# A two-layer graph kernel on one core: the first layer's experts moved in front, into the stage that sorts the edges

## The chip, the core and the metric

The program runs on one core of a Trainium2 chip. A core has a matrix engine (TensorE, PE in the profile, its weight loads PEld), a vector engine (VectorE, DVE), a scalar engine (ScalarE, ACT), GpSimd (POOL), a queue engine (SyncE, SP) and sixteen DMA engines. Every engine works through its own list of instructions in order; they meet at semaphores. The metric is the time of one launch in microseconds on the device.

## What is computed

x holds 128 graphs of 128 nodes with 128 features each. All 16384 nodes go through two layers. A layer is a graph network (added to x) and a mixture of experts (added to x again). Cut to what matters here:

```python
# layer 0: GIN, then experts that are chosen by attention over 524288 random edges
x = x + gin(layernorm(x), adj)                       # silu(rmsnorm(agg @ W1)) @ W2 per graph
xn = layernorm(x)                                    # input of the "edge layer"
scores = layernorm(gat(xn, edge_index)).mean(heads)  # softmax over the edges into each node
w, i = softmax(top_k(scores, 2))
for e in range(4):                                   # the edge layer's experts
    x += gate(i, w, e) * (gelu(xn @ W1[e] + b1[e]) @ W2[e] + b2[e])
# layer 1: attention inside each graph, then 8 experts chosen by a linear gate
x = x + elu(gat_dense(layernorm(x), adj))
xn = layernorm(x)
for e in range(8):
    x += gate1(e) * (gelu(xn @ W1[e] + b1[e]) @ W2[e] + b2[e])
```

The products xn @ W1[e] and the rest of an edge-layer expert depend on xn alone. Only the gate needs the edges.

## The kernel before

A group is four graphs (TB = 4 tiles of 128 nodes, 512 rows); there are 32 groups. x stays in SBUF all the time (`keep_x`). The program has stages that follow each other, each a block of its own: a block begins when every engine has left the one before.

The first stage, `sort_and_gin`, sorts the edge list on DVE with an exchange network (`sort_keys`, L173 to L188) and runs GIN for one group after the other beside it. DVE's list is written out by hand: the sort is cut into five slots per group (`SHARE`), and between the slots stand the small steps of GIN: the bias add of the hidden rows (`front_hb`, L549, four per group), the RMS factors and their diagonals (`front_diag`, L555), the add into x (L560) and the statistics of the next norms (up to L531). Some halves of the sort are turned by PE (`front_b_s`, L342) and copied back by ACT (L431). PE's list per group: aggregate (L358, L359), hidden (L365), turn_hidden (L372), second (L378), turn_adj (L349), turn_x (L385) and project (L391). turn_x needs the normalised rows `front_xn2`, which ACT makes at L436 together with the next group's `front_xn`: eight instructions, four for each. The turned rows go to DRAM (`xt_all`).

After it, `find_blocks` and `edge_tables` prepare the sorted list and the node table. The last stage, `layers`, runs iterations i of one hand-written order on each engine. An iteration treats four blocks of edges (`attend`: a gather by POOL, messages on DVE, two products on PE), and at set distances behind them three groups: m gets the edge layer's four experts, the bias and the norm; t gets the dense attention's second half; f gets the eight experts of layer 1. Before, m = i - 4, t = i - 5, f = i - 6, and the loop runs to i = 37.

An expert is `up` (two products of 128x512, L1410), `gelu` on ACT (L1551), `down` (eight products of 128x128, L1422) and on DVE four instructions that multiply by the gate and add into x (L1768). The products end in two PSUM banks `b_y`, so `down` of a unit waits until DVE has added the unit two before it:

```python
if place[u] > 1:
    last = units[place[u] - 2]
    pe.wait_ge(y_added[last[0]], nth(last))
```

`scores` makes the gates of QUAD groups at once, in iterations with i % QUAD == QUAD - 1, with QUAD = 4; `two_best` ends them. It works on QT = QUAD * TB = 16 node tiles at once with 16 values each, so most of its instructions are 128x256.

In `layers`, f0 to f7 below are the eight adds of group f on DVE, each four instructions of L1768.

Of the kernel before, what the change touches and what calls it, by code (L numbers as in the profile page):

```python
# [190 lines left out]
def sort_and_gin(nc, edge_index, net, bufs, src, dst, x, adj, w, xt_all, keep, nodes):  # L191
# [8 lines left out]
    HK = H // P  # L200
    x_keep, proj_keep = keep["x"], keep["h"]
# [12 lines left out]
    with Scope(nc, "front", "right") as s:  # L214
# [6 lines left out]
        xn2 = s.sb("xn2", [P, TB, P])  # L221
        agg_t = s.sb("agg_t", [P, TB, P])
        hb = s.sb("hb", [P, TB, H])
        unused = s.sb("unused", [P, TB, H], BF16)
# [17 lines left out]
        wg = s.sb("wg", [P, HC])  # L242
        b_s = [s.bank(f"b_s{k}") for k in range(2)]
# [31 lines left out]
        xt_stored = s.sem("xt_stored")  # L275
# [17 lines left out]
        def _(sp):  # L293
# [4 lines left out]

            load(0)
            sp.dma_start(src[:, :], edges[0]).then_inc(loaded, 16)  # L300
            sp.dma_start(dst[:, :], edges[1]).then_inc(loaded, 16)
            for to, what in ((w1[:, :], w["W1"]), (w2[:, :, :], w["W2"].rearrange("(k p) d -> p k d", p=P)),
# [5 lines left out]
                .then_inc(weights, 16)  # L308
            load(1)
            for g in range(groups):  # L310
                if g + 2 < groups:
                    load(g + 2)
                sp.wait_ge(xt_ready, g + 1)
                sp.dma_start(xt_all[g, :, :], flat(xt[:, :, :])).then_inc(xt_stored, 16)
            sp.wait_ge(xt_stored, 16 * groups)

        @block.gpsimd
        def _(pool):
# [5 lines left out]
            pool.wait_ge(weights, 16 * 7)  # L324
# [7 lines left out]
        def _(pe):  # L332
# [19 lines left out]
            def aggregate(g):  # L352
# [3 lines left out]
                after(pe, xt_ready, g)  # L356
# [5 lines left out]
            def hidden(g, j):  # L362

                after(pe, hb_ready, g * TB + j - 1)
                pe.matmul(b_h[j % 2][:, :], agg_t[:, j, :], w1[:, :], start=True, stop=True).then_inc(h_done, 1)  # L365

            def turn_hidden(g, c):

                if c > 1:
                    pe.wait_ge(ht_ready, g * HK + c - 1)  # L370
                for j in range(TB):
# [10 lines left out]
            def turn_x(g):  # L382
                pe.wait_ge(xn2_ready, g + 1)
                for j in range(TB):
                    mm = pe.transpose(b_xt[:, P * j:P * j + P], xn2[:, j, :], ident[:, :])  # L385
# [7 lines left out]

            pe.wait_ge(consts, 3)
            turn_adj(0)
            pe.wait_ge(weights, 16 * 7)
            pe.wait_ge(scaled, 1)
            for g in range(groups):
                aggregate(g)
                pe.wait_ge(agg_ready, g + 1)  # L400
                for j in range(2):
                    hidden(g, j)
                turn(turns_in(g, 0))
                for j in range(2, TB):
                    hidden(g, j)
                turn(turns_in(g, 1))
# [10 lines left out]
                if g + 1 < groups:  # L417
                    turn_adj(g + 1)
                turn(turns_in(g, 4))
                turn_x(g)  # L420
                project(g)

        @block.scalar
        def _(act):
# [19 lines left out]
            def square(g, j):  # L444
                act.wait_ge(hb_ready, g * TB + j + 1)
                act.activation(unused[:, j, :], hb[:, j, :], ACT.Square, accum_out=ss[:, j:j + 1]).then_inc(squared, 1)  # L446

            keep_adj(0)
            act.wait_ge(weights, 16 * 7)
            act.wait_ge(norms_ready, 1)  # L450
            normalise(xn, 0, TB, xn_ready)
            for g in range(groups):
                act.wait_ge(agg_done, g + 1)
                act.activation(flat(agg_t[:, :, :]), b_agg[:, :], ACT.Copy).then_inc(agg_ready, 1)
                keep_turned(turns_in(g, 0))
# [5 lines left out]
                keep_turned(turns_in(g, 2))  # L461
                for c in range(HK):
# [4 lines left out]
                keep_turned(turns_in(g, 3))  # L467
                if g + 1 < groups:
                    keep_adj(g + 1)
                keep_turned(turns_in(g, 4))  # L470
                act.wait_ge(norms_ready, g + 2)
                normalise(xn2, g, 0, xn2_ready)
                if g + 1 < groups:
                    normalise(xn, g + 1, TB, xn_ready)
                act.wait_ge(x_turned, g + 1)
                after(act, xt_stored, 16 * g)
                act.activation(flat(xt[:, :, :]), b_xt[:, :], ACT.Copy).then_inc(xt_ready, 1)

        @block.vector
        def _(v):  # L480
# [55 lines left out]
            v.wait_ge(weights, 16 * 7)  # L536
# [1452 lines left out]
```

## Time and profile before

| | us |
|---|---|
| median of three runs | 3741.68 (3739.59 to 3742.21) |
| the profiled execution | 3741.72 |
| its span in the profile | 3740.0 |
| first stage, to the start of the next block | 1454.2 |
| last stage, first instruction of its SP to the end | 1564.7 to 3740.0 |

The spans of stages are read from the timeline. The execution takes 1.7 us more than its span, and it stands at the median of the runs. Busy shares are means over stages with different limits, so the profile is read by stage: which engine's waits end last there. The numbers behind the argument stand further down.

### The profile page before, as it was taken

How to read it: one execution, taken by the hardware profiler on the slowest of the kernel's cores; microseconds unless marked ns; L12 is line 12 of the kernel's file. 1: busy time of each engine (PE TensorE's matmuls, PEld its weight loads, DVE VectorE, ACT ScalarE, POOL GpSimd, SP SyncE). 2: the span in 40 equal slices, each digit the busy share in tenths (PEclk: the TensorE clock that was granted, in tenths of full speed). 3: DMA queues.
4: the chain of work that ended last, by engine and by line, in shares of the span. 5: the costliest groups of instructions: out<-in, count | busy, mean ns of one | idle time of the engine just before them, and what ended most of it. 6: DMA issues, size and time to landing. Idle time of an engine off the chain costs nothing.

```text
span 3740.0 us, 50833 instructions
## 1 busy us (share of the span) xinstructions
PE 2555.7 (68%) x15767; PEld 1957.6 (52%) x15768; DVE 3106.6 (83%) x9517; ACT 1588.6 (42%) x2789; POOL 1191.1 (32%) x1230
## 2 busy tenths in 40 slices
PE   2545445565555554011588998989989899899998
PEld 1434334454444443010466766767767677676776
DVE  7999988998998987344789889898989988988665
ACT  1222222333322321122465655556656566565554
POOL 0000000000000000277776555656656565550000
PEclk9676767777777766555789999999999999999999
DMA  2000000000000000442322222322323222221000
GB/s 71 26 17 17 17 17 17 17 26 17 17 17 18 17 12 40 49 94 64 67 61 61 63 59 56 66 55 64 69 50 71 49 69 61 58 65 31 18 12 9
DMA packets 215272, 157.87 MB, mean 42 GB/s; under 512 B 84924, under 2 KB 172632, under 8 KB 214488
## 3 DMA queue, kind: packets, MB, share of 16 engines
q1 hardware_dynamic: 160872, 138.38, 13.1%
q0 software_dynamic: 37152, 14.34, 4.0%
q10 hardware_dynamic: 16976, 1.89, 0.6%
q8 instruction: 126, 2.06, 0.2%
q14 instruction: 146, 1.20, 0.1%
HBM read 132.98 MB, written 21.50 MB: 41 GB/s over the span
## 4 chain that ended last, share of the span: by engine, by line
DVE 23%; PE 23%; issue 4%; POOL 4%; ACT 3%; DVEq 0%; DMA 0%; POOLq 0%; ACTq 0%
PE lay_b_z L1410 9%; PE lay_b_y L1422 9%; POOL lay_got L1368 4%; DVE keep_x L1768 4%; DVE lay_oh L800 3%; PE lay_b_b L1452 2%; DVE lay_stats L1786 1%; DVE lay_xn L1794 1%; ACT lay_att L1607 1%; ACT L1551 1%; DVE lay_oht L1689 1%; PE lay_b_g L1486 1%; DVE lay_mv L105 1%; DVE lay_mv L104 1%; DVE lay_rstd L106 1%
## 5 line engine op out<-in xcount | busy, mean ns | idle before, releaser
L1368 POOL DMA_INDIRECT lay_got<-node_table,lay_idx x1152 | 1114.8, 968 | 686.4 <-DVE lay_parts L815 363.5
L1422 PEld LDWEIGHTS lay_b_y<-lay_w,lay_hid 128*128 128x128 f32 x6144 | 759.9, 195 | 281.3 <-issue 226.9
L1422 PE MATMUL lay_b_y<-lay_w,lay_hid 128*128 128x128 f32 x6144 | 767.0, 279 | 81.3 <-DVE keep_x L1768 81.1
L1410 PE MATMUL lay_b_z<-lay_xin,lay_w 128*128 128x512 f32 x1536 | 765.2, 621 | 50.5 <-ACT lay_hid L1551 50.5
L1551 ACT ACTIVATE lay_hid<-lay_b_z,lay_b 128x512 f32<-128x512 f32 x768 | 511.4, 684 | 382.2 <-PE lay_b_z L1410 377.7
L1768 DVE SCALAR_TENSOR_TENSOR keep_x<-lay_b_y,lay_gates,keep_x 128x128 f32<-128x128 f32 x1536 | 431.9, 344 | 172.1 <-PE lay_b_y L1422 154.7
L328 POOL TENSOR_TENSOR keep_x<-keep_x,front_b 128x512 f32<-128x512 f32 x32 | 58.4, 1823 | 1352.2 <-ACT front_xn L436 1352.2
L188 DVE TENSOR_TENSOR sort_keys<-sort_keys 128x1024 f32<-128x1024 f32 (+1 forms) x280 | 425.6, 1520 | 0.0
L187 DVE TENSOR_TENSOR sort_keys<-sort_keys 128x1024 f32<-128x1024 f32 (+1 forms) x280 | 417.8, 1492 | 5.4
L1410 PEld LDWEIGHTS lay_b_z<-lay_xin,lay_w 128*128 128x128 f32 x1536 | 270.1, 196 | 267.4 <-issue 166.2
L1629 ACT ACTIVATE lay_unused<-lay_hub_wide,lay_halves 128x1152 bf16<-128x1152 uint16 x256 | 320.1, 1250 | 164.8 <-DMA lay_hub_wide<-sorted_dst 160.7
L372 PE MATMUL front_b_ht<-front_diag,front_hb 128*128 128x128 f32 x1024 | 190.5, 370 | 262.5 <-DVE front_diag L555 262.5
L372 PEld LDWEIGHTS front_b_ht<-front_diag,front_hb 128*128 128x128 f32 x1024 | 183.8, 281 | 289.2 <-DVE front_diag L555 288.5
L385 PE MATMUL front_b_turn<-front_ident,front_xn 128*128 128x128 f32 x128 | 35.7, 434 | 299.9 <-ACT front_xn L436 299.9
L466 ACT ACTIVATE front_ht<-front_b_ht,front_rw 128x512 f32<-128x512 f32 x128 | 88.0, 688 | 312.1 <-PE front_b_ht L372 312.1
L436 ACT ACTIVATE front_xn<-keep_x,front_nmr,front_rstd 128x128 f32<-128x128 f32 x256 | 102.2, 481 | 243.7 <-DVE front_nmr L531 229.7
L800 DVE TENSOR_SCALAR lay_oh<-lay_iota_b,lay_low 128x128 bf16<-128x128 bf16 x1152 | 201.9, 284 | 0.0
L365 PE MATMUL front_b_h<-front_w,front_agg_t 128*128 128x512 f32 x256 | 150.0, 725 | 59.5 <-DVE front_hb L549 37.6
L385 PEld LDWEIGHTS front_b_turn<-front_ident,front_xn 128*128 128x128 f32 x128 | 22.9, 217 | 307.5 <-ACT front_xn L436 307.5
L1391 PE MATMUL lay_b_att<-lay_parts,lay_oh 128*128 128x60 bf16 x1152 | 59.4, 199 | 155.7 <-DVE lay_parts L815 155.7
L549 DVE TENSOR_TENSOR front_hb<-front_b_h,front_b 128x512 f32<-128x512 f32 x128 | 87.0, 690 | 92.0 <-PE front_b_h L365 90.4
L446 ACT ACTIVATE front_unused<-front_hb 128x512 bf16<-128x512 f32 x128 | 79.8, 625 | 139.8 <-DVE front_hb L549 137.0
(319 smaller groups left out, 3918.3 us busy)
## 6 DMA issues: line engine op xcount, KB each, us to landing
lay_wide<-sorted_dst SPq DMA_DIRECT2D x128, 288.0 KB
lay_hub_wide<-sorted_dst SPq DMA_DIRECT2D x128, 288.0 KB, 3.4
lay_got<-node_table,lay_idx POOLq DMA_INDIRECT x1152
front_adj<-in_adj SPq DMA_DIRECT2D x32, 256.0 KB, 3.1
keep_x<-in_x SPq DMA_DIRECT2D x32, 256.0 KB, 3.4
xt_all<-front_xt SPq DMA_DIRECT2D x32, 256.0 KB, 2.1
lay_xin<-xt_all SPq DMA_DIRECT2D x32, 256.0 KB
lay_adj<-in_adj SPq DMA_DIRECT2D x32, 256.0 KB
```

The lines of the kernel that those rows point to most:

```text
L187: me.mark(v.tensor_tensor(o[:, :, 0, :], s[:, :, 0, :], s[:, :, 1, :], ALU.min))
L188: return v.tensor_tensor(o[:, :, 1, :], s[:, :, 0, :], s[:, :, 1, :], ALU.max)
L365: pe.matmul(b_h[j % 2][:, :], agg_t[:, j, :], w1[:, :], start=True, stop=True).then_inc(h_done, 1)
L372: mm = pe.matmul(b_ht[c % 2][:, P * j:P * j + P], hb[:, j, P * c:P * c + P], diag[:, j, :], start=True, stop=True)
L436: ins = act.activation(to[:, j, :], x_keep[:, g * TB + j, :], ACT.Identity, scale=rstd[:, k + j:k + j + 1], bias=nmr[:, k + j:k + j + 1])
L800: ins = v.tensor_scalar(out[:, c, :], iota[:, :], lows[:, c:c + 1], None, ALU.is_equal)
L1368: pool.indirect_dma_start(out=got[:, b % RING, c, :], out_offset=None, in_=table, in_offset=bass.IndirectOffsetOnAxis(ap=idx[:, b % AHEAD, ...
L1410: pe.matmul(b_z[c][:, :], w1[n][:, e, P * c:P * c + P], flat(xin[n][g % 2][:, :, :]), start=True, stop=True).then_inc(z_done[n], 1)
L1422: mm = pe.matmul(b_y[k][:, P * j:P * j + P], hid[k][:, c, P * j:P * j + P], w2[n][:, e * HK + c, :], start=(c == 0), stop=(c == HK - 1))
L1551: act.activation(hid[k][:, c, :], b_z[c][:, :], ACT.Gelu, bias=b1[n][:, e * HK + c:e * HK + c + 1]).then_inc(hid_ready[n], 1)
L1629: act.activation(unused[:, :], hub_wide[:, b % 2, :], ACT.Sign, bias=halves[:, u, b:b + 1], accum_out=signs[:, u, b:b + 1]).then_inc(count ...
L1768: ins = v.scalar_tensor_tensor(out=here, in0=b_y[place[u] % 2][:, P * j:P * j + P], scalar=gates[n][:, g * TB + j, e:e + 1], in1=here, op0 ...
```

## The change

The edge layer's experts leave `layers`. In `sort_and_gin`, iteration g now also turns and projects group g - 1 and runs its four experts: PE's `up` and `down`, ACT's `gelu` and a copy `keep_y`, and one store per expert to a DRAM tensor `made` (4 x 32 pieces of 256 KB). The turned rows no longer go to DRAM. `front_xn2` is now made after the aggregate's copy, not before it. In `layers`, one load of 1 MB per group brings the four finished outputs into `y0` (two buffers), and DVE adds from there. QUAD is 2, so `scores` runs sixteen times, not eight, on half the columns, and m = i - 2, t = i - 3, f = i - 4: the loop ends at i = 35.

```diff
 def sort_and_gin(...):
+        xn2 = xn
+        m1 = s.sb("m1", [P, EXP, MK * P])
...
+            sp.dma_start(m1[:, :, :], w["M1"].rearrange("e d h -> d e h")).then_inc(weights, 16)
+            sp.dma_start(m2[:, :, :], w["M2"].rearrange("e (k p) d -> p (e k) d", p=P)).then_inc(weights, 16)
+            sp.dma_start(mb[:, :], w["mb"].rearrange("e (k p) -> p (e k)", p=P), allow_slow_non_contiguous=True)\
+                .then_inc(weights, 16)
...
-                sp.dma_start(xt_all[g, :, :], flat(xt[:, :, :])).then_inc(xt_stored, 16)
+                    sp.dma_start(made[g, e, :, :], y[:, n % 2, :]).then_inc(y_stored[n % 2], 16)
...
+            def up(g, e):
+                for c in range(MK):
+                    if e == 0:
+                        pe.wait_ge(hb_ready, min(g + 2, groups) * TB)
+                    after(pe, act_ready, MK * (g * EXP + e - 1) + c + 1)
+                    pe.matmul(b_h[c][:, :], m1[:, e, P * c:P * c + P], flat(xt[:, :, :]), start=True, stop=True)\
+                        .then_inc(z_done, 1)
...
             for g in range(groups):
                 aggregate(g)
                 pe.wait_ge(agg_ready, g + 1)
                 for j in range(2):
                     hidden(g, j)
+                if g > 0:
+                    turn_x(g - 1)
                 turn(turns_in(g, 0))
                 for j in range(2, TB):
                     hidden(g, j)
+                if g > 0:
+                    project(g - 1)
                 turn(turns_in(g, 1))
                 turn(turns_in(g, 2))
+                up(g - 1, 0)
+                up(g - 1, 1)
+                down(g - 1, 0)
                 pe.wait_ge(rms_ready, g * TB + TB)
                 for c in range(HK):
                     turn_hidden(g, c)
                 turn(turns_in(g, 3))
+                down(g - 1, 1)
...
                 if g + 1 < groups:
                     turn_adj(g + 1)
+                up(g - 1, 2)
                 turn(turns_in(g, 4))
-                turn_x(g)
-                project(g)
+                up(g - 1, 3)
+                down(g - 1, 2)
+                down(g - 1, 3)
+            g = groups - 1
+            turn_x(g)
+            project(g)
+            up(g, 0)
+            for e in range(EXP):
+                if e + 1 < EXP:
+                    up(g, e + 1)
+                down(g, e)
...
-            v.wait_ge(weights, 16 * 7)
+            v.wait_ge(weights, 16 * 10)
...
 def layers(...):
-    QUAD = 4
+    QUAD = 2
-    LAST = groups + 6
+    LAST = groups + QUAD + 2
...
+            def load_made(g):
+                after(sp, y_added[0], E0 * (g - 1))
+                sp.dma_start(y0[:, g % 2, :, :], made[g, :, :, :].rearrange("e p f -> p e f"))                    .then_inc(y0_in[g % 2], 16)
...
             for i in range(-1, LAST):
-                b, m, t, f = 4 * i + 2, i - 4, i - 5, i - 6
+                b, m, t, f = 4 * i + 2, i - QUAD, i - QUAD - 1, i - QUAD - 2
-                expert(0, m, 0)
                 apply_att(t)
-                expert(0, m, 1)
                 turn_gates(0, m)
                 attend(b)
-                expert(0, m, 2)
                 bias(0, m)
 
-                expert(0, m, 3)
-                expert(1, f, 0)
+                expert(f, 0)
                 attend(b + 1)
...
+                if n == 0:
+                    v.wait_ge(y0_in[g % 2], 16 * (g // 2) + 16)
+                    made_here = y0[:, g % 2, e, :]
```

PE in the first stage, one group from turn_hidden on, before:

```order
L372 MATMUL front_b_ht<-front_diag,front_hb 128x128 x16
L378 MATMUL front_b_o<-front_w,front_ht 128x128 x16
L349 MATMUL front_b_ht<-front_ident,front_adj 128x128 x4
L385 MATMUL front_b_turn<-front_ident,front_xn 128x128 x4
L391 MATMUL front_b_o<-front_wg,front_xt 128x16 x4
L358 MATMUL front_b_turn<-front_adj_t,front_xn 128x128
```

and now, from turn_x of the group before on (`front_m` are the experts' weights, `front_act_m` the gelu's outputs):

```order
L421 MATMUL front_b_turn<-front_ident,front_xn 128x128 x4
L395 MATMUL front_b_h<-front_w,front_agg_t 128x512 x2
L427 MATMUL front_b_o<-front_wg,front_xt 128x16 x4
L439 MATMUL front_b_h<-front_xt,front_m 128x512 x4
L458 MATMUL front_b_turn<-front_m,front_act_m 128x128 x8
L404 MATMUL front_b_ht<-front_diag,front_hb 128x128 x16
```

The turn and the projection stood between the adjacency's turn and the next aggregate; they now stand behind the aggregate, and two `up` and one `down` come ahead of turn_hidden.

ACT in the first stage, one group from the aggregate's copy on, before:

```order
L454 ACTIVATE front_agg_t<-front_b_turn 128x512
L431 ACTIVATE sort_keys<-front_b_s 128x512 x4
L446 ACTIVATE front_unused,front_ss<-front_hb 128x512 x4
L466 ACTIVATE front_ht<-front_b_ht,front_rw 128x512 x4
L431 ACTIVATE sort_keys<-front_b_s 128x512 x4
```

and now:

```order
L567 ACTIVATE front_agg_t<-front_b_turn 128x512
L522 ACTIVATE front_xn<-keep_x,front_nmr,front_rstd 128x128 x4
L559 ACTIVATE front_xt<-front_b_turn 128x512
L517 ACTIVATE sort_keys<-front_b_s 128x512 x4
L534 ACTIVATE front_ht,front_ss<-front_hb 128x512 x4
L543 ACTIVATE front_act_m<-front_b_h,front_mb 128x512 x4
L553 ACTIVATE front_y<-front_b_turn 128x512
L586 ACT_TABLE_LOAD
L586 ACTIVATE front_ht<-front_b_ht,front_rw 128x512 x4
```

Four gelu instructions, a copy and a table load now stand ahead of the silu instructions (L586), and a second table load follows later in the group, ahead of the third expert's gelu; 64 loads in all where the stage had two.

PE in `layers`, the end of one iteration and the start of the next, before:

```order
L1422 MATMUL lay_b_y<-lay_w_1,lay_hid 128x128 x8
L1478 MATMUL lay_b_g<-lay_ident,lay_att 128x128 x4
L1410 MATMUL lay_b_z<-lay_xin_1,lay_w_0 128x512 x2
L1422 MATMUL lay_b_y<-lay_w_0,lay_hid 128x128 x8
L1486 MATMUL lay_b_g<-lay_h,lay_att_t 128x128 x4
```

and now:

```order
L1589 MATMUL lay_b_g<-lay_ident,lay_att 128x128 x4
L1597 MATMUL lay_b_g<-lay_h,lay_att_t 128x128 x4
L1555 MATMUL lay_b_b<-lay_ident,lay_gates 4x128 x4
L1510 MATMUL lay_b_att<-lay_parts,lay_oh 128x60 x9
L1501 MATMUL lay_b_att<-keep_far_parts,lay_oht 128x12 x9
```

The edge layer's products (weights `lay_w_0`) are gone from the first part of an iteration; from f0 on the order is the same.

## Rows read from the trace of the kernel before

**Rows 1.** Windows: length, busy of PE, PEld, DVE, ACT, POOL, clock, DMA

```profile
800.00:1200.00 400.00, 224.44 (x1167) 182.31 (x1165) 360.67 (x687) 123.67 (x267) 12.16 (x9) 0.73 0.06 18
1750.00:2000.00 250.00, 166.05 (x1133) 123.72 (x1133) 199.22 (x814) 122.51 (x196) 186.14 (x193) 0.80 0.29 64
2500.00:3000.00 500.00, 453.32 (x3069) 340.58 (x3068) 451.99 (x1827) 306.07 (x506) 290.31 (x300) 0.98 0.27 61
```

**Rows 2.** Waits of DVE, 50 to 1454 us: total, times, longest

```profile
DVE front_hb L549 <- PE front_b_h L365: 90.4, 84, 6.1
```

**Rows 3.** DVE timeline: end of weigh, m 1, 10, 11, 12, 27, 31

```profile
1884.20 0.69 DVE L1822 TENSOR_REDUCE lay_negmax<-lay_lg 128x4 f32<-128x512 f32 x1
...
2430.65 0.69 DVE L1822 TENSOR_REDUCE lay_negmax<-lay_lg 128x4 f32<-128x512 f32 x1
...
2499.87 0.69 DVE L1822 TENSOR_REDUCE lay_negmax<-lay_lg 128x4 f32<-128x512 f32 x1
...
2556.98 0.69 DVE L1822 TENSOR_REDUCE lay_negmax<-lay_lg 128x4 f32<-128x512 f32 x1
...
3458.99 0.69 DVE L1822 TENSOR_REDUCE lay_negmax<-lay_lg 128x4 f32<-128x512 f32 x1
...
3665.01 0.69 DVE L1822 TENSOR_REDUCE lay_negmax<-lay_lg 128x4 f32<-128x512 f32 x1
```

**Rows 4.** Waits of DVE, 2000 to 3450 us

```profile
DVE keep_x L1768 <- PE lay_b_y L1422: 54.9, 46, 2.4
```

**Rows 5.** Timeline of PE, f4's `down` in one iteration

```profile
2544.34 2.02 PE L1422 MATMUL lay_b_y<-lay_w,lay_hid 128*128 128x128 f32 x16 [1.45 <-DVE keep_x L1768]
```

**Rows 6.** Page, costliest groups: count | busy us, mean ns | idle before

```profile
L1422 PE MATMUL lay_b_y<-lay_w,lay_hid 128*128 128x128 f32 x6144 | 767.0, 279 | 81.3 <-DVE keep_x L1768 81.1
L1410 PE MATMUL lay_b_z<-lay_xin,lay_w 128*128 128x512 f32 x1536 | 765.2, 621 | 50.5 <-ACT lay_hid L1551 50.5
```

**Rows 7.** Timeline of one first-stage group: start, us, engine, line, [idle before]

```profile
798.12 3.78 PE L365 MATMUL front_b_h<-front_w,front_agg_t 128*128 128x512 f32 x4 [0.69 <-ACT front_agg_t L454]
805.63 1.48 DVE L549 TENSOR_TENSOR front_hb<-front_b_h,front_b 128x512 f32<-128x512 f32 x2 [0.74 <-PE front_b_h L365]
811.80 0.88 DVE L555 TENSOR_SCALAR front_diag<-front_ident,front_rms 128x128 f32<-128x128 f32 x4
820.70 3.74 PE L378 MATMUL front_b_o<-front_w,front_ht 128*128 128x128 f32 x32
827.11 0.69 DVE L560 TENSOR_TENSOR keep_x<-keep_x,front_b_o 128x512 f32<-128x512 f32 x1
832.86 3.19 ACT L436 ACTIVATE front_xn<-keep_x,front_nmr,front_rstd 128x128 f32<-128x128 f32 x8 [7.36 <-DVE front_nmr L531]
```

**Rows 8.** Timeline of ACT in the last stage, a table load

```profile
2502.52 1.28 ACT L1551 ACT_TABLE_LOAD   x1
```

**Rows 9.** Timeline at the start, DVE's wait for the weights

```profile
20.41 0.29 DVE L537 TENSOR_SCALAR front_eps_ident<-front_ident,front_eps_col 128x128 f32<-128x128 f32 x1 [11.85 <-DMA front_rw<-in_L_gnn_rms_weight]
```

**Rows 10.** Timeline of DVE, the first and ninth block of edges

```profile
1589.98 0.27 DVE L806 TENSOR_REDUCE lay_look<-lay_b_att 128x36 f32<-128x108 f32 x1 [8.95 <-DMA lay_got<-node_table,lay_idx]
...
1676.87 0.27 DVE L806 TENSOR_REDUCE lay_look<-lay_b_att 128x36 f32<-128x108 f32 x1 [6.11 <-DMA lay_got<-node_table,lay_idx]
```

**Rows 11.** Timeline of DVE without blocks: expert add, start of norm2, last add

```profile
3532.23 1.13 DVE L1768 SCALAR_TENSOR_TENSOR keep_x<-lay_b_y,lay_gates,keep_x 128x128 f32<-128x128 f32 x4 [3.40 <-PE lay_b_y L1422]
...
3534.10 0.69 DVE L1843 SCALAR_TENSOR_TENSOR keep_x<-lay_hm,keep_x 128x512 f32<-128x512 f32 x1
...
3566.19 0.69 DVE L1781 TENSOR_TENSOR keep_x<-keep_x,lay_b_b 128x512 f32<-128x512 f32 x1
```

**Rows 12.** Lines by shape, from 1500 us on: count | busy us, mean ns

```profile
L1728 DVE TENSOR_TENSOR lay_agg<-lay_agg,lay_b_gat 128x256 f32<-128x256 f32 x8 | 3.4, 425 | 0.3
L1781 DVE TENSOR_TENSOR keep_x<-keep_x,lay_b_b 128x512 f32<-128x512 f32 x64 | 44.0, 688 | 8.5
L1843 DVE SCALAR_TENSOR_TENSOR keep_x<-lay_hm,keep_x 128x512 f32<-128x512 f32 x32 | 21.9, 685 | 0.0
```

More of the change, by code:

```diff
@@ L274, in sort_and_gin @@
         xt_ready = s.sem("xt_ready")
-        xt_stored = s.sem("xt_stored")
+        z_done = s.sem("z_done")
+        act_ready = s.sem("act_ready")
+        y_done = s.sem("y_done")
+        y_kept = s.sem("y_kept")
+        y_stored = [s.sem(f"y_stored{k}") for k in range(2)]
         proj_done = s.sem("proj_done")
@@ L312, in _ @@
                     load(g + 2)
-                sp.wait_ge(xt_ready, g + 1)
-                sp.dma_start(xt_all[g, :, :], flat(xt[:, :, :])).then_inc(xt_stored, 16)
-            sp.wait_ge(xt_stored, 16 * groups)
+                if g > 0:
+                    store(g - 1)
+            store(groups - 1)
+            for k in range(2):
+                sp.wait_ge(y_stored[k], 16 * groups * EXP // 2)
         @block.gpsimd
@@ L383, in turn_x @@
                 pe.wait_ge(xn2_ready, g + 1)
+                if g + 1 < groups:
+                    pe.wait_ge(agg_ready, g + 2)
+                else:
+                    after(pe, y_kept, EXP * (g - 1) + 3)
                 for j in range(TB):
@@ L392, in project, with down @@
                 mm.then_inc(proj_done, 1)
+            def up(g, e):
+                if g < 0:
+                    return
+                for c in range(MK):
[4 more added lines that the diff above has]
+                        .then_inc(z_done, 1)
+            def down(g, e):
+                if g < 0:
+                    return
+                n = g * EXP + e
+                pe.wait_ge(act_ready, MK * (n + 1))
+                bank = b_ht[1] if e == EXP - 1 else b_agg
+                if e == EXP - 1:
+                    pe.wait_ge(ht_ready, HK * min(g + 2, groups))
+                elif e == 0:
+                    pe.wait_ge(xt_ready, g + 1)
+                else:
+                    pe.wait_ge(y_kept, n)
+                for j in range(TB):
+                    for c in range(MK):
+                        mm = pe.matmul(bank[:, P * j:P * j + P], act_m[n % 2][:, c, P * j:P * j + P],
+                                       m2[:, e * MK + c, :], start=(c == 0), stop=(c == MK - 1))
+                mm.then_inc(y_done, 1)
             pe.wait_ge(consts, 3)
             turn_adj(0)
-            pe.wait_ge(weights, 16 * 7)
+            pe.wait_ge(weights, 16 * 10)
             pe.wait_ge(scaled, 1)
@@ L1086, in rank, with layers @@
     me.link(v.tensor_reduce(out, beat, AX.X, ALU.add))
-def layers(nc, adj, sorted_src, sorted_dst, first, table, xt_all, w, keep, out):
+def layers(nc, adj, sorted_src, sorted_dst, first, table, made, w, keep, out):
     x, acc, far_parts = keep["x"], keep["acc"], keep["far"]
@@ L1413, in down @@
-            def down(u):
-                n, g, e = u
-                k = place[u] % 2
-                pe.wait_ge(hid_ready[n], HK * nth(u))
-                if place[u] > 1:
-                    last = units[place[u] - 2]
-                    pe.wait_ge(y_added[last[0]], nth(last))
+                    after(pe, hid_ready, HK * (n - 1) + c + 1)
+                    pe.matmul(b_z[c][:, :], w1[:, e, P * c:P * c + P], flat(xin[g % 2][:, :, :]),
+                              start=True, stop=True).then_inc(z_done, 1)
@@ L1427, in expert @@
+            def expert(g, e):
                 if not has(g):
                     return
-                at = place[(n, g, e)]
-                if at == 0:
-                    up(units[0])
-                if at + 1 < len(units):
-                    up(units[at + 1])
-                down(units[at])
+                n = g * E1 + e
+                if n == 0:
+                    up(0, 0)
+                if n + 1 < groups * E1:
+                    up((n + 1) // E1, (n + 1) % E1)
+                down(g, e)
@@ L1665, in _ @@
                     exp_scores(i // QUAD)
-                expert(1, f, 7)
+                expert(f, 7)
                 count(b + 3)
```

265 lines of the change are left out of this document (149 added, 116 removed).

## The prediction, made before the changed kernel ran

> **What bounds the kernel now.** I read the windows first, because the mean shares mix stages. In the first stage DVE is busy 361 of 400 us and PE 224 at a mean clock of 0.73; in the last stage PE and DVE are both at nine tenths, PE at 0.98 [rows 1]. So the first stage is DVE's, with room on PE, and the last is shared. Then DVE's waits in the first stage: 90.4 us, in 84 pieces, all for the hidden products that follow the aggregate [rows 2]. Then the length of iterations in the last stage, by one instruction that stands once in each: 57.1 us without `scores` and 69.2 us with it, so `scores` and `two_best` show as 12.1 us [rows 3]. There DVE waits for PE's `down` 54.9 us in 1450 us, about 2.2 us in each of 25 iterations [rows 4]. The reader is to see that this is little: taking 16 us of PE work out of an iteration can't give 16 us back, as DVE's own list nearly fills it. And part of the wait isn't PE's load: f4's `down` stands 1.45 us until DVE has added f2 [rows 5], and from there PE's own list (seven halves of experts and the small products between) runs to f7. That part of the list is not changed.
>
> **First stage, the gain.** One expert on PE is an `up` of 4 x 0.498 us and a `down` of 16 x 0.125 us (765.2/1536 and 767.0/6144) [rows 6], so 4.0 us, and 16 us for a group. Behind DVE's norms ACT now makes four rows, not eight (half of 3.19 us), before PE's aggregate, and PE's turn and projection leave that chain too [rows 7]. So the hidden products come some us earlier, more than the mean wait of 90.4/31 = 2.9 us per group. All 90.4 us could go.
>
> **First stage, what the experts take back.** Two `up` and one `down` (6.0 us) stand between the last hidden add, which ended at 807.1, and the first diagonal, ready at 812.0 [rows 7]: 4.9 us, so turn_hidden comes 1.1 us later. If PE is at its low level there (four instructions of that size took 3.78 us, not 1.99 [rows 7]) it is 2.9 us. The second `down` adds 2.0 us ahead of second. Late in all: 3.1 to 4.9 us. The cover is that second ended at 824.4 and DVE wanted it at 827.1: 2.7 us, and some 2.5 us more in groups where no half of the sort is turned there. So DVE waits 0.4 to 2.2 us in some groups and nothing in others; I take 1.0 us in 31 groups, 30 us, and keep 60 of the 90. The table load ahead of silu costs ACT 1.28 us [rows 8]; it stands while ACT has to wait for turn_hidden anyway, and that product now comes from a busy PE. Against each other I put both at nothing; uncovered the load would be 31 x 1.28 = 40 us. The third and fourth expert and the second load lie behind DVE's norms, where PE had waited; the aggregate then may start 4 us later than its inputs without DVE's seeing it. The stores (four of 256 KB a group) have a buffer each and a share of the queues that the first stage doesn't fill.
>
> **First stage, its ends.** At the start DVE waited 11.85 us for the weights, until 20.4 us [rows 9]; 1 MB more and a strided bias now come behind them. No row has the price: I take 5 us, a bit under half of that wait (bounds 0 and 10). At the end the last group's four experts follow the last projection with nothing beside them: 16.0 us, 1.8 more for a first `up` at the low level, and ACT's steps between: 20 us (16 to 26). The first stage: -60 + 5 + 20 = -35 us; from -74 (all waits gone, cheap ends) to +25 (none gone).
>
> **Last stage, the loop.** It has two iterations fewer, and groups start two earlier. *Start:* iterations with edge blocks alone were five and are three; eight blocks took 1676.87 - 1589.98 = 86.9 us [rows 10], so -87. *Tail:* four iterations without blocks took 3665.01 - 3458.99 = 206.0 us [rows 3]; two are left. Of 51.5 us each, the stretch from norm2 to the last add (32.8 us [rows 11]) keeps its order; the other 18.7 hold three waits for edge experts like the one of 3.40 us [rows 11], some 8 us, and these go. 2 x 43.5 = 87, so -119 (bounds -103 and -130). What follows after m = 31 is two iterations of eight experts as before. *Full iterations* were 26 in 1884.20 to 3458.99, 60.6 us each [rows 3], and are 28.
>
> **Last stage, the price of gates for two groups.** `scores` now works on half the columns, twice as often. 128x256 took 425 ns and 128x512 685 ns [rows 12], 1.02 ns a column, so 128x128 is 295: seventeen instructions save 2.2 us, the smaller ones perhaps 0.8. A call shows then as 12.1 - 3.0 = 9.1 us, in every second iteration. A mean iteration of (3 x 57.1 + 69.2)/4 = 60.1 us becomes 57.1 + 9.1/2 = 61.7, near 1.1 more with the 0.4 us that the edge experts' own waits give. 28 x 61.7 - 1574.8 = +153 us, less 0.4 x 28 = 11; and one early iteration gets a `scores`, +9. (By these rows the steady part of the loop is not made faster at all.)
>
> **Last stage, the rest.** DVE's 512 adds read SBUF, not PSUM: two-operand instructions of 128x512 took 688 ns with PSUM and 685 without [rows 12], so nothing. The Trainium skill, "VectorE: DVE Perf Modes", in the section on the TRN2 errata, gives 58 cycles beside the elements for SBUF sources and 120 for PSUM; by it, as an estimate, the adds would gain 33 us and the sum would be 3629. These rows don't show that difference, and I go by them. The load of 1 MB a group is issued an iteration ahead, beside a DMA share of 0.27 [rows 1], so nothing. PE, with 16 us less of some 52, has longer pauses; in the stretch where only group m ran it was busy 66% at a clock of 0.80 [rows 1]. I take 10 us for it (0 to 56, below). The last stage: -87 - 119 + 153 - 11 + 9 + 10 = -45 us.
>
> **The sum.** -35 - 45 = -80 us on a span of 3740.0. The profiled execution's 3741.72 and the median 3741.68 are the same, so 3662 us, with 3625 to 3695 for this case alone.
>
> **Rivals.** *PE slows down in the last stage.* From f4's `down` to f7's PE works some 16 us on its own, and in iterations without `scores` DVE waits for that. At 0.80 [rows 1] they take 20 us: 4 us in 14 iterations, 56 where I have 10. 3708 us. For it: PE's busy share falls to that stretch's. Against: the 16 us are one unbroken run. The Trainium skill, "TensorE: Matmul & The Clock Gate", section "What's actually happening", has it that the throttled state is the default and that activity releases it; here 0.73 at 56% busy and 0.98 at 91% [rows 1] agree with it, and it speaks against this change in the last stage and for it in the first. *The waits in the first stage only move* from the hidden products to the experts: no 60 us, 3722. For it: DVE has five more places a group where PE or ACT may be late. *Slower:* second comes too late in every group. If the two `up` and two `down` ahead of it run at the low level, they take 15 us, not 8, and the cover of 2.7 us is gone; DVE then waits at L560. At 5 us a group, where I have 1, it is 4 x 31 = 124 us, 3786. It decides from 1.0 + 80/31 = 3.6 us a group. For it: the clock of 0.73. Against: PE has 16 us more to do in 44 and so fewer pauses. *Better:* all 90 us go (-30), and the last stage's waits go too (2.2 us in 28 iterations, of which 11 are counted: -50), and no clock is lost (-10): 3572. Against it: rows 5. That the change doesn't do what it says I leave out: the order of the instructions has 37 iterations' products where there were 39, and no edge expert in them.
>
> **How the numbers follow.** The forecast 0.54; PE slower in the last stage 0.15; waits that move 0.10; slower 0.08; better 0.13. The range from 3590 to 3725 holds the forecast's bounds, nearly all of the second and third, and a little of the best: 0.8. A change of 0.2%, 7.5 us, is what a measurement can tell from none. Faster by more: 0.89 (all but the slower one and the upper end of the third); within: 0.03; slower: 0.08.
>
> **What would show it.** The first stage should end some 35 us sooner (at about 1420), DVE's waits for hidden products nearly gone, and a wait of about 1 us at its add of second new. At a first-stage clock near 0.9 the experts were hot. In the last stage the first `weigh` should come 87 + 35 us sooner, iterations alternate near 57 and 66 us, and those without blocks take about 43.5. The prediction is wrong if the mean of two neighbouring full iterations is far from 61.5, or the period of a first-stage group (44 us) doesn't fall by about 2.

## The result, and the profile after

The changed kernel takes 3635.75 us (median of eight runs, 3628.7 to 3642.36), the kernel before 3741.81: a ratio of 0.9716, interval 0.9704 to 0.9728, 106 us faster. The forecast was 80 faster. The profiled execution took 3644.47 us (span 3642.9), the longest of its runs; against the profiled execution before it is 97 us shorter, and the sums below are made with it.

The windows of the changed kernel, of the stretches of [rows 1] (length, busy of PE, PEld, DVE, ACT, POOL, clock, DMA):

```profile
800.00:1200.00 400.00, 329.86 (x1986) 249.03 (x1985) 383.93 (x746) 228.32 (x417) 16.60 (x10) 0.97 0.12 40
2500.00:3000.00 500.00, 378.51 (x2339) 282.62 (x2340) 453.91 (x1872) 254.84 (x423) 284.35 (x290) 0.84 0.30 72
```

In the first stage DVE is busy 384 of 400 us, where it was 361, and PE runs at a granted clock of 0.97, where it was 0.73. In the last stage the clock fell from 0.98 to 0.84, but DVE is as busy as before. Its waits from 50 to 1400 us, which answer to [rows 2]:

```profile
DVE front_hb L674 <- PE front_b_h L395: 24.5, 22, 1.8
DVE edge_h L693 <- PE front_b_o L427: 7.2, 1, 7.2
DVE keep_x L689 <- issue: 5.4, 2, 2.8
...
DVE keep_x L689 <- DVE sort_keys L188: 1.7, 2, 0.9
DVE keep_x L689 <- PE front_b_o L410: 1.0, 1, 1.0
```

The wait for hidden products fell from 90.4 to 24.5 us. The add of second (L689) has a new wait of 8.1 us in all (5.4 + 1.7 + 1.0). Here are the two ends of the stage on DVE's timeline. The first is the wait for the weights (it was 11.85, [rows 9]). The second is the wait for the next stage's first POOL work, and no engine begins that stage before the last four experts are stored (the wait was 3.83 before):

```profile
23.84 0.29 DVE L666 TENSOR_SCALAR front_eps_ident<-front_ident,front_eps_col 128x128 f32<-128x128 f32 x1 [14.99 <-DMA front_mb<-in_L_ffn_b]
...
1414.65 2.29 DVE L850 TENSOR_SCALAR sort_keys<-sort_keys 128x4096 int32<-128x4096 int32 x1 [22.93 <-POOL find_ident L802]
```

The kernel before reached that last instruction at 1457.76, so the first stage is 43.1 us shorter. The last stage by the end of `weigh`, as in [rows 3] (m = 0, 1, 10, 11, 12, 29, 31):

```profile
1700.67 0.69 DVE L1928 TENSOR_REDUCE lay_negmax<-lay_lg 128x4 f32<-128x512 f32 x1
1757.17 0.69 DVE L1928 TENSOR_REDUCE lay_negmax<-lay_lg 128x4 f32<-128x512 f32 x1
...
2304.04 0.69 DVE L1928 TENSOR_REDUCE lay_negmax<-lay_lg 128x4 f32<-128x512 f32 x1
2370.50 0.69 DVE L1928 TENSOR_REDUCE lay_negmax<-lay_lg 128x4 f32<-128x512 f32 x1
2426.84 0.69 DVE L1928 TENSOR_REDUCE lay_negmax<-lay_lg 128x4 f32<-128x512 f32 x1
...
3475.12 0.69 DVE L1928 TENSOR_REDUCE lay_negmax<-lay_lg 128x4 f32<-128x512 f32 x1
...
3567.99 0.69 DVE L1928 TENSOR_REDUCE lay_negmax<-lay_lg 128x4 f32<-128x512 f32 x1
```

Iterations alternate: 66.5 us with `scores` (2370.50 - 2304.04), 56.3 without. The 28 full ones, m = 1 to 29, take 61.4 us each; the two without blocks 46.4. From the first block of edges (1547.33) to m = 0 it is 153.3 us, where it was 243.9. DVE's waits for `down`, 2000 to 3350 us, and its lines by shape there (count | busy us, mean ns):

```profile
DVE keep_x L1874 <- PE lay_b_y L1533: 32.2, 23, 2.3
```

```profile
L1874 DVE SCALAR_TENSOR_TENSOR keep_x<-lay_b_y,lay_gates,keep_x 128x128 f32<-128x128 f32 x696 | 195.7, 345 | 40.1 <-PE lay_b_y L1533 32.2 <-issue 3.5
...
L1874 DVE SCALAR_TENSOR_TENSOR keep_x<-lay_y,lay_gates,keep_x 128x128 f32<-128x128 f32 x352 | 100.0, 347 | 0.0
...
L1829 DVE TENSOR_TENSOR lay_agg<-lay_agg,lay_b_gat 128x128 f32<-128x128 f32 x11 | 3.2, 292 | 0.4
```

The add from SBUF (`lay_y`) takes 347 ns, that from PSUM (`lay_b_y`) 345. An instruction of `scores` with 128x128 takes 292 ns, where the prediction had worked out 295.

### The profile page after: what moved, and what is told of

Same layout as the page of the kernel before. It is cut to its first block, busy times and chain, and to the rows that moved or that the text cites. A ratio compares the mean times of both kernels' runs of the same rounds, so it can differ in the third digit from the quotient of the medians.

```text
span 3642.9 us, 51935 instructions
## 1 busy us (share of the span) xinstructions
PE 2619.8 (72%) x15767; PEld 1958.9 (54%) x15768; DVE 3155.1 (87%) x9861; ACT 1731.2 (48%) x2980; POOL 1208.1 (33%) x1230
## 4 chain that ended last, share of the span: by engine, by line
DVE 38%; PE 10%; issue 6%; POOL 4%; ACT 1%; DVEq 0%; DMA 0%; POOLq 0%; ACTq 0%
DVE keep_x L1874 8%; PE lay_b_y L1533 5%; DVE lay_oh L929 4%; POOL lay_got L1487 4%; PE lay_b_z L1524 3%; DVE lay_stats L1892 1%; DVE lay_xn L1900 1%; DVE lay_oht L1790 1%; DVE lay_left L942 1%; DVE lay_hp L1937 1%; DVE lay_parts L943 1%; DVE lay_parts L941 1%; DVE lay_parts L944 1%; DVE lay_msg L938 1%; DVE lay_mv L105 1%
## 5 line engine op out<-in xcount | busy, mean ns | idle before, releaser
L1533 PEld LDWEIGHTS lay_b_y<-lay_w,lay_hid 128*128 128x128 f32 x4096 | 554.4, 212 | 272.4 <-issue 255.3
L1533 PE MATMUL lay_b_y<-lay_w,lay_hid 128*128 128x128 f32 x4096 | 559.7, 295 | 110.3 <-DVE keep_x L1874 105.4
L1524 PE MATMUL lay_b_z<-lay_xin,lay_w 128*128 128x512 f32 x1024 | 577.7, 693 | 1.8 <-ACT lay_hid L1656 1.8
L1656 ACT ACTIVATE lay_hid<-lay_b_z,lay_b 128x512 f32<-128x512 f32 x512 | 338.4, 683 | 396.5 <-PE lay_b_z L1524 394.0
L1874 DVE SCALAR_TENSOR_TENSOR keep_x<-lay_b_y,lay_gates,keep_x 128x128 f32<-128x128 f32 x1024 | 287.9, 345 | 89.2 <-PE lay_b_y L1533 79.7
L439 PE MATMUL front_b_h<-front_xt,front_m 128*128 128x512 f32 x512 | 267.3, 654 | 53.3 <-ACT front_act_m L543 26.9
L543 ACT ACTIVATE front_act_m<-front_b_h,front_mb 128x512 f32<-128x512 f32 x256 | 172.7, 687 | 87.1 <-PE front_b_h L439 86.7
L458 PEld LDWEIGHTS front_b_turn<-front_m,front_act_m 128*128 128x128 f32 x1536 | 185.5, 193 | 31.4 <-issue 31.4
L439 PEld LDWEIGHTS front_b_h<-front_xt,front_m 128*128 128x128 f32 x512 | 93.1, 204 | 177.6 <-ACT front_act_m L543 100.2
L458 PE MATMUL front_b_turn<-front_m,front_act_m 128*128 128x128 f32 x1536 | 188.3, 276 | 0.0
L404 PE MATMUL front_b_ht<-front_diag,front_hb 128*128 128x128 f32 x1024 | 146.2, 306 | 54.4 <-DVE front_diag L684 43.8
```

Of the source, the lines that this page charges most:

```text
L404: mm = pe.matmul(b_ht[c % 2][:, P * j:P * j + P], hb[:, j, P * c:P * c + P], diag[:, j, :], start=True, stop=True)
L439: pe.matmul(b_h[c][:, :], m1[:, e, P * c:P * c + P], flat(xt[:, :, :]), start=True, stop=True)\
L458: mm = pe.matmul(bank[:, P * j:P * j + P], act_m[n % 2][:, c, P * j:P * j + P], m2[:, e * MK + c, :], start=(c == 0), stop=(c == MK - 1))
L1524: pe.matmul(b_z[c][:, :], w1[:, e, P * c:P * c + P], flat(xin[g % 2][:, :, :]), start=True, stop=True).then_inc(z_done, 1)
L1533: mm = pe.matmul(b_y[n % 2][:, P * j:P * j + P], hid[n % 2][:, c, P * j:P * j + P], w2[:, e * HK + c, :], start=(c == 0), stop=(c == HK - 1))
L1656: act.activation(hid[n % 2][:, c, :], b_z[c][:, :], ACT.Gelu, bias=b1[:, e * HK + c:e * HK + c + 1]).then_inc(hid_ready, 1)
```

## The experiments

The change has three parts: the order of the first stage (the second norm's rows, the turn and the projection behind the next aggregate), the experts' move, and the gates for two groups with everything two iterations sooner.

**The gates put back.** The changed kernel with four groups at a time:

```diff
-    QUAD = 2
+    QUAD = 4
```

> The changed kernel with one number put back: gates for four groups at a time, and so m, t, f again four, five and six iterations behind. The experts stay in the first stage. Theory A (the terms of the prediction, with the rows of the changed kernel): two light iterations more at the start +90, 26 full iterations of 59.4 us (56.3 + 12.1/4) in place of 28 of 61.4 us -174, two iterations without blocks more at the end +93, the first pair -6: about +3, so 3639 us, and the gates for two groups at a time bring next to nothing. Rival B: coming two iterations sooner is what pays, since two whole iterations of 46 to 61 us go; then 3720 to 3740. Rival C: the halved scores cost more than the two iterations bring; then 3610 or less.

Measured: 3661.5 us, ratio 0.9794 (0.9776 to 0.9812). So the gates for two groups bring 26 us; none of the three had it. The start (+92 us) and the end (+93) were as summed, and the first pair was -10, not -6. The loop was not as summed: from m = 1 to m = 27 an iteration took 60.4 us, not 59.4. With four groups, three iterations without `scores` follow each other, and in those DVE waits for `down`: 58.3 us from 2000 to 3350 us, where the changed kernel has 32.2:

```profile
DVE keep_x L1874 <- PE lay_b_y L1533: 58.3, 36, 2.4
```

**The gates alone.** The kernel before with two groups at a time:

```diff
-    QUAD = 4
+    QUAD = 2
...
-    LAST = groups + 6
+    LAST = groups + QUAD + 2
...
-                b, m, t, f = 4 * i + 2, i - 4, i - 5, i - 6
+                b, m, t, f = 4 * i + 2, i - QUAD, i - QUAD - 1, i - QUAD - 2
```

> The kernel before with gates for two groups at a time and m, t, f two, three and four iterations behind; the edge layer's experts stay in the last stage. Theory A (the prediction's terms): start -87, 28 full iterations of 62.2 us (57.1 + 10.1/2) in place of 26 of 60.6 us +166, two iterations of 51.5 us fewer at the end -103, one early scores +6: -18, so 3724 us. Rival B (two whole iterations saved): 3630 to 3650. If A holds here and in the run with gates for four groups, nearly all of the gain is the experts' move.

Measured: 3712.43 us, ratio 0.9919 (0.9903 to 0.9936): 30 us faster. That is theory A with its loop too dear: 28 full iterations took 61.7 us each, not 62.2, which is 13 us in all. Here are two neighbouring iterations at the end of `weigh`, one without `scores` and one with it:

```profile
2298.77 0.69 DVE L1822 TENSOR_REDUCE lay_negmax<-lay_lg 128x4 f32<-128x512 f32 x1
2355.99 0.69 DVE L1822 TENSOR_REDUCE lay_negmax<-lay_lg 128x4 f32<-128x512 f32 x1
2422.33 0.69 DVE L1822 TENSOR_REDUCE lay_negmax<-lay_lg 128x4 f32<-128x512 f32 x1
```

57.2 and 66.3 us: `scores` shows as 9.1 us, the value that the prediction had worked out from the smaller width. The changed kernel's iterations of 56.3 and 66.5 have 16 us less PE work each and are no shorter by more than 0.9. Taking four experts off PE gives next to nothing in an iteration that DVE's list fills.

**The order alone.** The kernel before, with only the order of the first stage changed. PE's part of the edit is shown; ACT's rows of the second norm and DVE's copy of the projection move as in the changed kernel:

```diff
                 for j in range(2):
                     hidden(g, j)
+                if g > 0:
+                    turn_x(g - 1)
...
                     hidden(g, j)
+                if g > 0:
+                    project(g - 1)
...
                 turn(turns_in(g, 4))
-                turn_x(g)
-                project(g)
```

> The kernel before with one thing: in the first stage the second norm's rows, turn_x and the projection of a group stand behind the next group's aggregate, as in the changed kernel; no expert is moved, and the turned rows still go to DRAM. Theory A (the shorter chain from DVE's norms to the hidden products takes the waits away): DVE's 90 us of waits for hidden products fall to about 25, the first stage is 55 to 65 us shorter, 3680 to 3690 us. Rival B (the waits went because PE, kept busy by the experts, ran the hidden products at the high level): PE's clock stays near 0.72 here and 55 to 70 us of waits stay; 3710 to 3725 us.

Measured: 3662.38 us, ratio 0.9795 (0.9779 to 0.9812): 80 us faster. The window of PE, the wait for hidden products, and DVE's first instruction of the next stage:

```profile
800.00:1200.00 400.00, 224.04 (x1255) 186.02 (x1253) 383.18 (x720) 130.22 (x282) 14.74 (x9) 0.76 0.06 19
```

```profile
DVE front_hb L562 <- PE front_b_h L370: 22.3, 31, 2.9
```

```profile
1379.74 2.29 DVE L738 TENSOR_SCALAR sort_keys<-sort_keys 128x4096 int32<-128x4096 int32 x1 [3.84 <-POOL find_ident L690]
```

PE's clock is 0.76, near [rows 1], and yet the waits are gone as in the changed kernel. So it was the chain, not the clock. The first stage is 78 us shorter than before, and 35 us shorter than in the changed kernel.

**Order and gates, no expert moved.** This is the last two edits together.

> The kernel before with both side changes and without the main one: turn_x and the projection behind the aggregate, gates for two groups at a time and two iterations sooner; the edge layer's experts stay in the last stage. Theory A (the runs so far add up: the order alone -80, the gates alone -30, and moving the experts is worth nothing, as the 26 us that it takes from the last stage are given back in the first): 3742 - 110 = 3632 us, level with the changed kernel within 10. Rival B (the gates for two groups pay fully only when PE has no edge experts, or the order only when PE is busy): 3655 us or more.

Measured: 3629.41 us, ratio 0.9702 (0.9685 to 0.9719). It adds up, and this kernel, in which no expert moved, is not slower than the changed one. The medians as a table:

| | gates for four groups | for two |
|---|---|---|
| as before | 3742 | 3712 |
| order of the first stage | 3662 | 3629 |
| order, and experts in the first stage | 3661.5 | 3636 |

The order is worth 80 us, the gates some 30. The experts' move, the large part of the change, is worth nothing as it was built: 1 us less with gates for four groups, 6 us (0.2%) more with gates for two.

**More work ahead of turn_hidden.** To price a late second:

```diff
-                    pe.matmul(b_h[c][:, :], m1[:, e, P * c:P * c + P], flat(xt[:, :, :]), start=True, stop=True)\
-                        .then_inc(z_done, 1)
+                    for _ in range(5 if e < 2 else 1):
+                        mm = pe.matmul(b_h[c][:, :], m1[:, e, P * c:P * c + P], flat(xt[:, :, :]), start=True, stop=True)
+                    mm.then_inc(z_done, 1)
```

> The changed kernel with each up of the first two experts of a group issued five times in place of once, into the same banks: 16 more products of 128x512, some 7 us, on PE ahead of turn_hidden in each of 31 groups. Theory A (PE has 2.4 us to wait for the diagonals there, and behind it the add of second new has a slack of 0.03 to 7 us, in ten groups under 0.9): 4.5 us later, less the slack of each group, 77 us in all, 3710 us. Rival B (DVE's sort covers it): 3640 us. Rival C (no cover left at all): 31 x 7, 3850 us.

Measured: 3967.35 us, ratio 1.0604 (1.0585 to 1.0623). The dose was twice what was meant: a product of 128x512 shows as two records of 0.43 us, so 16 products are 13.8 us. The first stage grew by 329 us, and 14 of them are the last group's own copies. That leaves 10.2 us a group, so some 3.6 of the 13.8 us were covered. With that dose theory A's sum (11.4 us late in 31 groups, less slacks of 65 us in all, and the 14) is 302 us and rival C's 442, so it is A. Its 2.4 us for the diagonals were too much, though. In the changed kernel PE waits 37.2 us for them in all, 1.2 a group, and with 2.1 us of slack a group the cover is 3.3 us. The waits came where theory A said, at the add of second (first line, the dose, 50 to 1744 us; second line, the changed kernel's PE, 80 to 1400 us):

```profile
DVE keep_x L690 <- issue: 293.2, 29, 16.4
...
PE front_b_ht L404 <- DVE front_diag L684: 37.2, 18, 2.6
```

**No table loads.** Silu for gelu in the first stage's experts:

```diff
-                    act.activation(act_m[n % 2][:, c, :], b_h[c][:, :], ACT.Gelu,
+                    act.activation(act_m[n % 2][:, c, :], b_h[c][:, :], ACT.Silu,
```

> The changed kernel with silu in place of gelu in the edge layer's experts (that part of the result differs), so that ACT loads no table within the first stage's groups: 62 loads of 1.28 us fewer. Theory A (the loads stand where ACT waits for turn_hidden, or behind DVE's norms, and cost nothing): 3636 us within 8. Rival B (one load a group stands in the chain to the add of second new): up to 31 x 1.28 = 40 us faster, 3596 to 3615.

Measured: 3625.13 us, ratio 0.969 (0.9672 to 0.9707), about 11 us faster than the changed kernel, with intervals that just touch. It lies between the two theories and nearer to A. The stage has 65 loads in the changed kernel's trace and two here, so they keep ACT for 63 x 1.28 = 81 us and cost about 11. The size is rough: the first stage ended at 1398.6 us here, and between 1404.1 and 1414.7 in the four profiled executions that have the same stage with the loads. DVE's waits for hidden products are 16.5 us here and those at the add of second 3.2, so what the loads cost is part of the waits shown above and doesn't come on top of them. One load of the changed kernel on ACT's timeline, with the instruction behind it:

```profile
1008.33 1.28 ACT L543 ACT_TABLE_LOAD   x1
1009.62 1.27 ACT L543 ACTIVATE front_act_m<-front_b_h,front_mb 128x512 f32<-128x512 f32 x2
```

The gelu starts when the load ends. The Trainium skill, "ScalarE: Activation LUTs", section "What ACT_TABLE_LOAD costs", gives about 1283 ns for the load, which this row agrees with, and about 1380 ns more for a drain, which this row does not show.

**Filling PE's pauses in the last stage.** Two tries, the first with 48 products at each of two places, the second with 20. One place of the second:

```diff
+                for k in range(20 if n == 0 else 0):
+                    pe.matmul(b_b[:, P * (k % TB):P * (k % TB) + P], ident[:, :], ident[:, :], start=True, stop=True)
```

> The changed kernel with 96 more products of 128x128 (about 12 us) on PE in every iteration of the last stage where a group is m, in the place where the edge experts stood; nothing reads them. They should lift the granted clock of that stage from 0.85 to 0.95 or more. Theory A (the stage is DVE's, and the lower clock costs nothing): iterations stay at 56.3 and 66.4 us, 3636 us within 10. Rival B (the lower clock costs what the rival in the prediction says, 4 us where DVE waits for down): DVE's waits for down fall from 1.4 us an iteration to 0.5 or less, 20 to 40 us faster, 3596 to 3616. Rival C (PE's list is nearly full): 3660 or more.

Measured: 4012.74 us, ratio 1.0723 (1.0705 to 1.0741). It says nothing about the clock. Each product showed as two records, so 24 us were added and not 12, and PE's list became the bound: plain iterations took 69 us.

> The changed kernel with extra products of 128x128 on PE at the start of an iteration of the last stage, 20 ahead of the gates' turn and 20 ahead of the bias, which nothing reads; a product shows as two records, so 40 are some 10 us at the high level (the first try had 24 us of them, which made PE the bound). Theory A (PE's low level stands only where DVE waits for nothing): the clock rises to 0.9 or more and plain iterations stay at 56.3 us: 3636 us within 8. Rival B (the low level has a price): plain iterations shrink by 1 us or more, 3620 us or less. Rival C (10 us in that place are on DVE's path): 3660 us or more.

Measured with 20 products at each place: 3638.81 us, ratio 0.9729 (0.9715 to 0.9744), the changed kernel's time. Its window, and two neighbouring ends of `weigh`:

```profile
2500.00:3000.00 500.00, 421.07 (x3063) 345.19 (x3061) 458.31 (x1884) 258.67 (x428) 287.58 (x294) 0.93 0.32 74
```

```profile
2364.56 0.69 DVE L1932 TENSOR_REDUCE lay_negmax<-lay_lg 128x4 f32<-128x512 f32 x1
2420.87 0.69 DVE L1932 TENSOR_REDUCE lay_negmax<-lay_lg 128x4 f32<-128x512 f32 x1
```

The clock rose from 0.84 to 0.93, and the plain iteration stayed at 56.3 us. Theory A: the lower clock costs nothing here. The changed kernel's own timeline says where PE's low level stands. The lines are the `up` of the first expert of one iteration, then that of f5, and DVE's longest wait in an iteration without `scores`:

```profile
2810.40 3.78 PE L1524 MATMUL lay_b_z<-lay_xin,lay_w 128*128 128x512 f32 x4
...
2844.48 1.98 PE L1524 MATMUL lay_b_z<-lay_xin,lay_w 128*128 128x512 f32 x4
```

```profile
2799.97 1.13 DVE L1874 SCALAR_TENSOR_TENSOR keep_x<-lay_b_y,lay_gates,keep_x 128x128 f32<-128x128 f32 x4 [1.86 <-PE lay_b_y L1533]
```

The `up` at 2810 takes nearly twice the time of the one at 2844; it follows ten us (2800 to 2810) in which PE was busy 5.6. DVE waits for nothing there. Where it does wait, at the end of an iteration, PE runs at the high level, and the wait is 1.86 us, and it was 1.86 us before the change too.

**The ends mended.** The last 2.6% of the sort (`REST`, 26 shares beside 32 x 30) is held back until behind the last group's norms, and the experts' weights have their own semaphore:

```diff
-        return net.total * (g * SHARE[-1] + SHARE[slot]) / (groups * SHARE[-1])
+        return net.total * (g * SHARE[-1] + SHARE[slot]) / (groups * SHARE[-1] + REST)
...
+            sort(groups, 0, net.total)
             v.wait_ge(proj_done, groups)
...
-            v.wait_ge(weights, 16 * 10)
+            v.wait_ge(weights, 16 * 7)
```

> The changed kernel with its two ends mended: the last 2.6% of the sort (about 26 us of DVE) is held back until behind the last group's norms, beside the last four experts; and the experts' weights have a semaphore of their own, so that the start waits for seven loads, not ten. Theory A (the ends cost what the trace shows: 19.1 us more wait for the next stage, 1.7 for the projection, 3.4 at the start, 24 in all; each group loses 0.8 us of sort as cover, which costs something in the third of the groups where the add of second new had no slack, about 8 us): 3636 - 16 = 3620 us. Rival B (the cover that the groups lose is worth as much as the end): 3630 to 3640 us.

Measured: 3613.68 us, ratio 0.9654 (0.9635 to 0.9674), 22 us below the changed kernel, theory A. The wait for the next stage fell from 22.9 to 7.4 us, and the wait at the add of second, for the lost cover, rose from 5.4 to 14.8:

```profile
DVE keep_x L693 <- issue: 14.8, 6, 4.5
DVE sort_keys L855 <- POOL find_ident L807: 7.4, 1, 7.4
```

**Second ahead of the second expert's down**, on top of that:

```diff
-                down(g - 1, 1)
                 pe.wait_ge(ht_ready, g * HK + HK)
...
                 mm.then_inc(out_done, 1)
+                down(g - 1, 1)
```

> The version with both ends mended, and besides the second expert's down behind second, not ahead of it, so that about 2 us of PE leave the chain to DVE's add of second new in every group. Theory A (the 15 us of waits that are left at that add, in the groups without slack, are this lateness): 12 us faster, 3602 us. Rival B (down now stands ahead of the next adjacency's turn and makes the aggregate late, or the waits come from the table load): 3610 to 3620 us.

Measured: 3612.39 us, ratio 0.9654 (0.9641 to 0.9667), no change. The wait moved, as rival B had it: less at the add of second, and more for the hidden products (17.9 us in the run before):

```profile
DVE front_hb L678 <- PE front_b_h L397: 24.2, 30, 1.8
DVE keep_x L693 <- issue: 8.8, 4, 3.9
```

## Why the prediction came out near, and which of its terms did not

**What bounds the kernel** held for the first stage. The last was called shared, with DVE's list nearly filling it; it is DVE's more than the terms allowed for, as the gates-alone run shows.

**The gain of the first stage** was the right mechanism. All 90.4 us were said to go at most; 65.9 went (to 24.5), and some 7 us more of DVE's waits for turned halves and the projection. The order-alone run shows that this part needs no expert. That the net came near, 65 us (65.9 + 7 - 8.1) where 60 were booked, is in part luck: 24.5 us of waits stayed that were all to go, and 22 us of the lateness that was booked against them did not come.

**What the experts take back** was mis-sized in both directions. The late second was booked at 30 us and cost 8.1 (4.7 to 5.8 in three other profiled executions with this first stage). The step behind it failed: it read 4.9 us between the last hidden add and the first diagonal in one group, set 6.0 us of PE work against them, and had turn_hidden 1.1 us late. Two groups later in the same trace the stretch is 7.3 us (the first of the four diagonals is ready at 899.48, the last add ended at 892.17):

```profile
890.88 1.29 DVE L549 TENSOR_TENSOR front_hb<-front_b_h,front_b 128x512 f32<-128x512 f32 x2
...
899.26 0.88 DVE L555 TENSOR_SCALAR front_diag<-front_ident,front_rms 128x128 f32<-128x128 f32 x4
```

It is 7 us or more in 22 of the 32 groups, near 5 in seven and 3.5 in the first three. So the work fits in most groups, and in 18 of 31 groups PE still waited for the diagonals (37.2 us in all). The table loads were booked at nothing and cost about 11 by the run without them, within the waits named here. The ends were booked at 25 and cost 24.2: 3.4 at the start (23.84 against 20.41), 19.1 and 1.7 at the end. Compared with the order alone, the first stage pays 3.4 + 19.1 + 1.7 + 8.1, and 2.2 at the hidden products: 34.5 of the 34.9 us that lie between 1414.65 and 1379.74. The first stage in sum: -43, forecast -35. In the three other profiled executions with this first stage it ended at 1404.1, 1407.5 and 1409.7, so its gain is 43 to 54 us, of which this execution shows the least. The period of a first-stage group, by its 31 steps from the first add of second to the last, fell from 43.8 to 41.6 us, as the prediction asked. The stores share two buffers, where it gave each its own, and no wait of ACT for them shows.

**The last stage's loop** went nearly as summed: start -90.6 (forecast -87), the early `scores` +6.2 (+9), 28 full iterations +143.2 (+142 with the edge waits), the tail -113.2 (-119: iterations without blocks take 46.4 us, not 43.5). A plain iteration is 56.35 us, forecast 56.7, and `scores` shows as 10.1 us in these rows, forecast 9.1; the two misses offset each other, and two neighbouring iterations average 61.4, forecast 61.5.

**The clock** was the step that failed in the last stage: +10 us booked, nothing found. Rival "PE slows down" had the fall of the clock near (to 0.84, it took 0.80) and the price wrong: it priced a mean clock over the stretch from f4 to f7, and the low level stands in another part of the iteration. With it the last stage comes to -54, forecast -45.

**The SBUF operand** was put at no gain from [rows 12], and 347 against 345 ns bears it out. The Trainium skill, "VectorE: DVE Perf Modes", section on the TRN2 errata, has 58 cycles for SBUF and 120 for PSUM beside the elements; that difference, by which the estimate was 33 us, is not seen in these rows.

**The rivals.** "The waits only move" happened on a small scale: 8.1 us at the add of second. "Second too late in every group" has its mechanism, which the dose shows, but not its price: PE had more room ahead of the diagonals than it was given, and the first `up` of a group took 1.98 us, the high level's time, in most groups (over 2.4 us in 12 of 32). "Better" came in one part, the clock that cost nothing; 24.5 us of the waits in the first stage and 32.2 in the last stayed.

**What the prediction didn't ask** is what each part is worth alone. By its own terms the experts' move would have been a loss: 55 us in the first stage against some 17 in the last. Measured, it is next to nothing, by the table above. What it takes from the last stage (2281.1 us from DVE's first instruction behind the first stage to the end with the order alone, 2255.6 with the experts moved and four groups: 25.5) it gives back in the first (1379.74 and 1404.1 us: 24.4). With its ends mended it pays 16 us over the run without it (3613.68 against 3629.41), and that is, level with the last one, the fastest version here.

## What to carry to other kernels

When a change has a main idea and some moves that came along with it, run them apart: here two moves of a few lines carried the gain, and the large part carried none. Moving work off an engine pays only in the stretches where someone waits for it, and what it costs at the ends of the stage that takes it (a longer first load, a tail with nothing beside it) can be bought back by holding some independent work for those ends. A falling mean clock is not a price until the slow stretch is found and someone waits for it.

## What the runs showed of the hardware

A granted clock of 0.84 and one of 0.93 gave the same time in the last stage. Sixty-three table loads of 1.28 us cost about 11 us by the medians, and the next instruction started 0.01 us behind the load that is shown. On PE a product of 128x512 or 128x128 in f32 shows as two records, so the two doses that were sized by products were twice what was meant.
